# The two-sided sums of the last two conditionings, made beside the low-rank mixture and kept in memory

### What does this kernel compute?

```python
def _bi_wkv(r, k, v, w, u, time_emb):          # r = x, k = v = side input
    tf = sigmoid(sum(time_emb, -1))[:, None, None]
    decay = exp(-exp(w))[None, :] * (0.5 + 0.5 * tf[:, :, 0])
    ek = exp(minimum(k, 30.0)); ekv = ek * v
    def step(carry, x):
        a, b = carry
        ekv_t, ek_t = x
        a = a * decay + ekv_t
        b = b * decay + ek_t
        return ((a, b), (a, b))
    _, (nf, df) = lax.scan(step, init, (ekv_t, ek_t))
    _, (nb, db) = lax.scan(step, init, (ekv_t, ek_t), reverse=True)
    euk = exp(minimum(u[None, None, :] + k, 30.0))
    num = nf + nb - ekv + euk * v
    den = df + db - ek + euk
    return sigmoid(r) * (num / maximum(den, 1e-08)) * (0.8 + 0.2 * tf)
...
# block 3, for each token and each of its k = 0, 1 chosen experts
x1, x3 = x @ W1.T + low_rank1(e), x @ W3.T + low_rank3(e)
x2 = silu(x1) * x3
out = out + (x2 @ W2.T + low_rank2(x2, e)) * rw[:, k:k + 1]
...
# block 4: 16 heads over 4 groups of keys and values, 4 x 256 tokens, head size 128
q, k = rope(layernorm(q)), rope(layernorm(k))
attn = softmax(where(causal, q @ k.T / sqrt(128), -inf))
out = (attn @ v * sigmoid(gate)) @ w_o.T
...
x = x + block_n(cond_n(x, side, side, w, u, time_emb))     # n = 0 .. 7
```

### What does the change do?

- During the mixture each half now runs four jobs: first half (4,0), (4,1), (5,0), (5,1), second half (6,0), (6,1), (7,0), (7,1), in seven steps after each unit instead of four.
- The last product of the jobs of blocks 6 and 7 is written in place and stored from there to a tensor in memory (`late_factors`, 2 x 2 x 128 x 1024 floats, 2 MB). The jobs of block 7 wait for the stores of block 6 before they write the same tiles.
- The grouped attention loads the factor of block 6 into buffer 2 at its start and that of block 7 into buffer 0 when it turns to its second group of weights. Its side steps on VectorE and ScalarE are gone.

```diff
@@ -23,6 +23,7 @@
 SLOT = (0, 1, 0, 1, 0, 1, 2, 0)
+LATE = 6, 7
@@ -96,6 +97,7 @@
         self.db = [b(f"wkv_db{i}", [P, TOK]) for i in range(2)]
+        self.late = nc.dram_tensor("late_factors", [2, CT, P, TOK], F32).ap()
         self.high = self.base
@@ -175,6 +177,8 @@
         if j:
             e.wait_ge(*k["wkv_num"].at(j))
+        if l == LATE[1]:
+            e.wait_ge(*k[f"late_stored{j % 2}"].at(16))
         e.tensor_scalar(k.euk[:, :], k.kv[:, ct, :], k.vcol("cond_u", l * CT + ct), 30.0, ALU.add, ALU.min).then_inc(k["wkv_exponent"].up(), 1)
         yield
@@ -223,7 +227,10 @@
     e.wait_ge(*k["wkv_num"].at(j + 1))
-    e.tensor_tensor(k.factors[SLOT[l]][:, ct, :], k.nb[j % 2][:, :], k.db[j % 2][:, :], ALU.mult).then_inc(k["factor_ready"].up(), 1)
+    if l in LATE:
+        e.tensor_tensor(k.nb[j % 2][:, :], k.nb[j % 2][:, :], k.db[j % 2][:, :], ALU.mult).then_inc(k["late_factor"].up(), 1)
+    else:
+        e.tensor_tensor(k.factors[SLOT[l]][:, ct, :], k.nb[j % 2][:, :], k.db[j % 2][:, :], ALU.mult).then_inc(k["factor_ready"].up(), 1)
@@ -277,7 +284,10 @@
 def condition_vector(k, e, l, h):
-    e.wait_ge(*k["factor_ready"].at(2 * l))
+    if l in LATE:
+        e.wait_ge(*k[f"load_factor{l}"].at(16))
+    else:
+        e.wait_ge(*k["factor_ready"].at(2 * l))
     e.wait_ge(*k["sigmoid"].at(2 * l + h + 1))
     e.tensor_tensor(k.XC[:, :, half(h)], k.XC[:, :, half(h)], k.factors[SLOT[l]][:, :, half(h)], ALU.mult).then_inc(k["conditioned"].up(), 1)
@@ -1728,6 +1738,19 @@
+def lora_late_sync(k, e):
+
+    for l in LATE:
+        for ct in range(CT):
+            j = 2 * l + ct - 2
+            e.wait_ge(*k["late_factor"].at(j - 2 * LATE[0] + 3))
+            e.dma_start(k.late[l - LATE[0], ct], k.nb[j % 2][:, :]).then_inc(k[f"late_stored{j % 2}"].up(16), 16)
+
+
+def late_factor_sync(k, e, l):
+    e.dma_start(k.factors[SLOT[l]][:, :, :], k.late[l - LATE[0]].rearrange("c p t -> p c t")).then_inc(k[f"load_factor{l}"].up(16), 16)
+
+
 def lora_vector(k, e):
@@ -1775,7 +1798,7 @@
     units = m.order()
     for h in range(NH):
-        background = wkv_vector(k, e, [(4 + h, 0), (4 + h, 1)])
+        background = wkv_vector(k, e, [(4 + 2 * h, 0), (4 + 2 * h, 1), (5 + 2 * h, 0), (5 + 2 * h, 1)])
         for c in range(CT):
             e.wait_ge(*k["r_spread_out"].at(6 * h + 2 * c + 2))
@@ -1799,7 +1822,7 @@
                 e.wait_ge(*k["r_spread_out"].at(6 * h + 6))
             e.tensor_tensor(m.y[i][ft % 3][:, :], m.sl[i][:, :], m.rwb[:, i, :], ALU.mult).then_inc(k["r_weighted"].up(), 1)
-            step(background, 4)
+            step(background, 7)
             if h and x == 8:
                 grouped_centre(k, e, 0)
@@ -1830,7 +1853,7 @@
         e.copy(m.rows[:, half(h)], banks[6 + h][0:18, :]).then_inc(k["r_rows_kept"].up(), 1)
     for h in range(NH):
-        background = wkv_scalar(k, e, [(4 + h, 0), (4 + h, 1)])
+        background = wkv_scalar(k, e, [(4 + 2 * h, 0), (4 + 2 * h, 1), (5 + 2 * h, 0), (5 + 2 * h, 1)])
         if h:
             e.wait_ge(*k["r_low_sum"].at(2))
@@ -2043,7 +2066,13 @@
     for i in range(2):
         quantised_chunk(k, e, i)
+    for i in range(2):
+        e.wait_ge(*k[f"late_stored{i}"].at(32))
+    late_factor_sync(k, e, 6)
+    e.wait_ge(*k["conditioned"].at(10))
     for g in range(m.KV):
+        if g == 1:
+            late_factor_sync(k, e, 7)
         if g:
             grouped_swap_sync(k, e, 2 * g - 2)
@@ -2206,7 +2235,6 @@
     m = k.grouped
-    background = wkv_vector(k, e, [(6, 0), (6, 1), (7, 0), (7, 1)])
     e.wait_ge(*k["load_g"].at(48))
@@ -2245,12 +2273,10 @@
             if s == 5 and n in (0, 1, 3, 5, 6):
                 quantised_greatest(k, e, (0, 1, 3, 5, 6).index(n))
-            if new is not None and s < 6:
-                step(background, 2)
-    grouped_last_vector(k, e, background)
-
-
-def grouped_last_vector(k, e, background):
+    grouped_last_vector(k, e)
+
+
+def grouped_last_vector(k, e):
     a = k.grouped.STEPS - 1
@@ -2286,7 +2312,6 @@
     quantised_weights(k, e, 2)
-    run_out(background)
     arrive(k, e)
@@ -2362,7 +2387,6 @@
     m = k.grouped
-    background = wkv_scalar(k, e, [(6, 0), (6, 1), (7, 0), (7, 1)], True)
     for n in range(m.PASSES - 2):
@@ -2388,14 +2412,10 @@
                         grouped_turned_out(k, e, now, 0, 1)
                 grouped_log(k, e, new)
-                if n % 2:
-                    step(background, 1)
                 grouped_root(k, e, new, 0, 2)
                 if old is None:
                     grouped_tanh(k, e, new, 2)
                 grouped_root(k, e, new, 2, m.R + 1)
-                if n % 2:
-                    step(background, 1)
             if s == 6 and now is not None:
                 grouped_normal(k, e, now, 5)
@@ -2408,11 +2428,7 @@
                 grouped_copy(k, e, new, s)
-            if new is not None and s < 6:
-                if n or s:
-                    step(background, 4 if n == 0 and s == 1 else 1 if s == 5 and n % 2 else 2)
     grouped_last_scalar(k, e)
-    run_out(background)
@@ -3643,6 +3659,7 @@
     grouped_ahead_sync(k, sync)
+    lora_late_sync(k, sync)
     lora_tensor(k, tensor)
```

### Where does the old version spend its time?

The page is one execution under the profiler, slowest core; times in us unless marked ns, Lnnn a source line. Parts: engine busy times, 40 slices in busy tenths (PEclk is TensorE's granted clock), DMA queues, the critical chain, the costliest instruction groups (busy, mean ns, idle before and its releaser), DMA issues.

```text
span 1628.1 us, 16550 instructions
## 1 busy us (share of the span) xinstructions
PE 1464.5 (90%) x5269; PEld 789.8 (49%) x5280; DVE 1202.9 (74%) x1962; ACT 890.5 (55%) x1604; POOL 371.1 (23%) x239
## 2 busy tenths in 40 slices
PE   5886999999899999988999999767888888999998
PEld 2444465577444444444555555333233333477776
DVE  8784686466476367588898988686999999656655
ACT  6454286456233123468787878476866534245443
POOL 1000432160100001000000000020489876023332
PEclk9996999999899999999999999887999999999999
DMA  4001793350400000221121212102000000111110
GB/s 136 1 1 42 266 328 129 81 108 1 155 0 0 0 16 1 73 61 56 27 74 24 77 21 83 48 1 85 0 1 0 1 1 0 55 44 45 55 44 27
DMA packets 45942, 88.18 MB, mean 54 GB/s; under 512 B 10208, under 2 KB 27552, under 8 KB 43552
## 3 DMA queue, kind: packets, MB, share of 16 engines
q1 hardware_dynamic: 40768, 61.42, 13.1%
q0 software_dynamic: 5088, 25.69, 4.5%
HBM read 70.44 MB, written 7.22 MB: 48 GB/s over the span
## 4 chain that ended last, share of the span: by engine, by line
PE 34%; DVE 9%; ACT 6%; issue 4%; POOL 4%; PEldq 1%; DMA 0%; POOLq 0%; DVEq 0%; SPq 0%; ACTq 0%; PEld 0%
PE bank L159 25%; PE bank L3282 3%; POOL s_bu L3177 3%; DVE s_bu L2997 2%; PE bank L2522 2%; PE bank L2498 1%; DVE s_bu L2992 1%; PE bank L3208 1%; DVE g_p L2169 1%; PE bank L2509 1%; DVE g_th L2188 1%; PEldq L147 1%; POOL q_t L2745 1%; DVE q_g L2727 0%; ACT g_p L2335 0%
## 5 line engine op out<-in xcount | busy, mean ns | idle before, releaser
L3177 POOL TENSOR_TENSOR s_bu<-s_rep,s_du 128x1024 f32<-128x1024 f32 x64 | 150.5, 2356 | 88.7 <-ACT s_rep L3045 52.7
L2992 DVE TENSOR_TENSOR_SCAN s_bu<-bank,s_bu 128x1024 f32<-128x1024 f32 x64 | 146.0, 2282 | 4.7 <-POOL s_bu L3177 2.7
L159 PE MATMUL bank<-e_xs,e_wsp 128*128 128x512 f32 x528 | 127.7, 391 | 0.7 <-issue 0.7
L3282 PE MATMUL bank<-s_bu,ident 128*128 128x512 f32 x256 | 123.1, 603 | 0.7 <-DVE s_dl L2949 0.2
L3061 ACT ACTIVATE bank<-s_dl,s_an 128x510 f32<-128x510 f32 x128 | 82.8, 683 | 53.1 <-DVE s_bu L2992 53.1
L2745 POOL TENSOR_TENSOR q_t<-q_t,q_g 128x704 f32<-128x704 f32 x8 | 13.7, 1718 | 429.0 <-ACT q_t L2790 429.0
L159 PEld LDWEIGHTS bank<-e_xs,e_wsp 128*128 128x128 f32 x528 | 99.0, 188 | 22.8 <-issue 1.9
L159 PE MATMUL bank<-r_am,r_b 128*128 128x512 f32 x240 | 106.0, 592 | 1.4 <-DVE r_am L1789 1.4
L1855 ACT ACTIVATE r_sl<-bank 128x512 f32<-128x512 f32 x28 | 16.7, 598 | 128.7 <-PE bank L159 128.6
L159 PE MATMUL bank<-conditioned,g_wqk 128*128 128x512 f32 x160 | 79.6, 623 | 8.0 <-ACT g_th L2360 7.8
L3392 DVE TENSOR_TENSOR e_s<-e_s,bank 128x512 f32<-128x512 f32 (+1 forms) x50 | 34.3, 686 | 68.8 <-ACT e_s L3524 68.7
(11 more groups left out here) (529 smaller groups left out, 3521.4 us busy)
## 6 DMA issues: line engine op xcount, KB each, us to landing
g_turn<-g_q SPq DMA_DIRECT2D x64, 128.0 KB, 2.3
e_wgu<-in_e_gu SPq DMA_DIRECT2D x22, 256.0 KB, 2.7
b_vw<-b_values SPq DMA_DIRECT2D x48, 64.0 KB, 3.3
e_wd<-in_e_down SPq DMA_DIRECT2D x22, 128.0 KB, 2.7
r_w<-in_r_w SPq DMA_DIRECT2D x3, 896.0 KB, 8.2
g_wqk<-in_g_qk SPq DMA_DIRECT2D x4, 640.0 KB, 4.0
g_wgv<-in_g_gv SPq DMA_DIRECT2D x4, 640.0 KB, 3.8
g_wo<-in_g_wo SPq DMA_DIRECT2D x4, 512.0 KB, 3.5
```

The lines of the kernel that those rows point to most:

```text
L159: last = e.matmul(out, lhs, rhs, start=start and n == 0, stop=stop and n == len(pairs) - 1, skip_group_check=True)
L2992: e.tensor_tensor_scan(b, flat(k.pairs[n % 2][:, :, :]), b, 0.0, ALU.mult, ALU.add).then_inc(k["s_scanned"].up(), 1)
L3177: e.tensor_tensor(m.bu[n % m.NBU][:, :, :], m.rep[:, 2 * np:2 * np + 2, :], m.du[:, et, half(h)].unsqueeze(1).to_broadcast([P, 2, HALF]), ...
L3282: summed = e.matmul(banks[6][:, :], k.ident[:, :], m.bu[(n - 1) % m.NBU][:, i, :], start=np == 0 and i == 0, stop=np == m.NP - 1 and i == ...
```

### How long did it take before?

| | |
|---|---|
| median of 3 runs | 1629.18 us (1627.47 to 1632.87) |
| profiled execution | 1629.31 us, span 1628.1 us |
| TensorE (PE) busy | 1464.5 us, 90% of the span |
| VectorE (DVE) busy | 1202.9 us, 74% |
| ScalarE (ACT) busy | 890.5 us, 55% |
| GpSimd (POOL) busy | 371.1 us, 23% |
| granted clock of TensorE, mean | 0.965 |
| low-rank mixture | about 410 to 676 us of the span |
| grouped attention | about 676 to 1046 us |

### What was expected?

TensorE was taken to bound both stages before, VectorE the mixture after. Per half 10 + 2 + 3 us, so 2 x 15 = 30 us more, less 6 us from the attention, gave 1653 us, between 1640 and 1668.

### Did it help?

Slower: a run takes 2.4% more time than it did.

The changed kernel takes 1671.32 us (median of 4 runs, 1667.54 to 1671.51), the kernel before 1629.18 us: a ratio of 1.0241 with a 95% interval of 1.0210 to 1.0272, so 42 us more. The profiled execution after took 1671.51 us, its span is 1670.1 us. The forecast was 1653 us, 1640 to 1668: the direction was right, the rise was 1.75 times the 24 us that were predicted.

The account below looks back on a forecast made before the run.

Parts of the forecast that it names:

- What bounds the two stages before, TensorE: Mixture and grouped attention: TensorE is the limit, busy 84.46 of 85 and 89.35 of 90 us, and 39.09 of 40 us.
- Two more make 99 us in a stretch of 85 ... I take 95, so 10 us more per half: Each mixture half: two added jobs make VectorE the limit; 99 us of work, taken as 95 for overlap, 10 us more.
- 2 us for held Silus: Each mixture half: some unit waits for a Silu held behind the jobs' exponentials, an estimated 2 us.
- Three microseconds per half for the steps behind the last unit: End of each mixture half: side steps run ahead of the low-rank sums TensorE waits for, an estimated 3 us.
- Six microseconds back from the attention: Grouped attention: TensorE can win only its idle time; the tanh wait and other waits of the first two passes give 6 us.
- the gain expected there: Attention's wait on the tanh, 7.8 us over two passes: should lose the one logarithm of a job standing ahead of it.
- The stores and the reloads ... land hidden: Factors stored to memory and loaded back for the attention, 2 MB each way: the transfers land hidden.
- The strongest way to the other side: Mixture grows only 12 us, attention regains 20 us through idle time and clock: 1621 us; faster by over 0.3% given 0.06.

### Why was the prediction right about the direction and wrong about the size?

The main cause of the 42 us is the mixture of experts, which grew by 52.9 us: 18.0 in each of its two halves of 14 units and 16.9 in the two transitions behind them. Seven side steps on VectorE, instead of four, now stand ahead of each product that TensorE waits for, and seven ahead of the low-rank sums, where none stood. The grouped attention returned 12.5 us. The remaining +1.6 us are the other stretches, which differ by more from one execution to another.

**What bounds the two stages before, TensorE: right.** TensorE filled 84.46 of 85 us of the mixture before, and what it lost there is in the time. With the attention's side jobs simply left out and the mixture as before, the kernel took 1615.7 us beside 1629.7, so the gain in the attention was 14 us and could not cover the mixture's loss.

**"Two more make 99 us in a stretch of 85 ... I take 95, so 10 us more per half", and 2 us for held Silus: the step that failed.** It took the longer of two engines' totals for the time of the half. VectorE's occupied time was 88.8 us from the first to the last weighting of the first half. With the last seven steps, which stand behind that, it comes to about 97 us, so the 95 was nearly right as an amount. But TensorE needs 81.5 us, neither engine was full, and the half took 99.5. The two hand work to and fro in every unit: TensorE may start a new tile only after VectorE's product for the tile two before it, and VectorE's next product waits for TensorE and the Silu. In the first half TensorE waited 7.9 us more for such products than before (8.4 instead of 0.5), ran 5.1 us longer on matmuls at the lower of its two clocks behind these waits (40 matmuls busy for 23.2 us instead of 18.1), and the last product came 4.4 us behind its Silu; that is 17.4 of the 18.0 us.

Three runs bear it out. The kernel before with its side jobs done in seven steps a unit instead of four, so by the seventh unit, and no work added, took 1645.5 us beside 1629.3: its halves grew from 81.5 to 90.0 and 88.9 us by the rate alone; the changed kernel keeps that rate for all 14 units. The changed kernel with half of the scans left out had 77.5 us of VectorE's work in the first half, less than TensorE's 81.5, and still took 91.9 us. And with ScalarE's functions of the added jobs left out the halves shrank by only 2.7 and 1.4 us, most of which can be chance, as a first half that an edit left alone differed by 3.0 us. The amount matters as a floor: in the first half 88.8 - 81.5 = 7.3 us could not be avoided, and the other 10.7 us are VectorE's own waits in the chain. That split is argued; the 10.4 us that stayed with half of the scans out agree with it. Shifting steps from units of odd number to those of even number did not win them back (97.4 and 102.2 us); a sharing-out that does was not found, and whether one exists stays open.

**Three microseconds per half for the steps behind the last unit: mis-sized.** The transitions grew by 9.3 and 7.6 us. In the first one 9.7 us of side steps, 2.4 of them a wait for ScalarE, ran between the last weighting and the low-rank sums, TensorE waited 7.56 us for these in the first transition and 5.5 us in the second, and in the first 14 matmuls then took 8.55 us instead of 6.28. With those seven steps moved behind the sums the kernel took 1649.7 us instead of 1671.3; 12.7 us of that gain lie in the transitions, 5.7 in parts that the edit doesn't touch. Of the edits that leave no work out this one took back the most.

**Six microseconds back from the attention: half of what came, 12.5 us.** TensorE's steady share rose from 39.09 to 39.98 of 40 us; the 3.9 us of idle time between the first 80 us and the last 40 of the attention, for which the sum had no term, are gone. The rest came at the start: its first 80 us hold 214 matmuls instead of 194, at a granted clock of 0.91 and 0.96 instead of 0.87 and 0.91, with 13.5 us idle instead of 15.1. The wait for the tanh was hardly touched (7.8 to 6.8 us), so the gain expected there did not come from there.

**"The stores and the reloads ... land hidden": wrong for the reloads.** The two loads of 1 MB stand in the queue ahead of the turned queries of the first pass, which landed after 6.0 instead of 3.5 us. TensorE waited 4.7 us for what VectorE makes of them. With the side jobs of the attention left out as above, leaving out the stores and the loads too took the attention from 344.4 to 340.5 us and the kernel from 1615.7 to 1611.2. No wait for the stores shows in the trace of the changed kernel.

The sum, as predicted and as measured: units 24 and 36.0, transitions 6 and 16.9, attention -6 and -12.5, the other stretches 0 and +1.6; 24 and 42.0 us. By luck the attention's larger gain hid 6.5 us of what the mixture cost beyond the forecast. The strongest way to the other side, work that fills VectorE's gaps at nearly no cost, failed on the first of these terms: the gaps were 25.89 us in 85 us of the first half, but spread over eight waits for a Silu, the longest 4.6 us.

### What carries over to other kernels?

Size side work by the slack between two hand-overs of the critical chain, not by an engine's idle total: find the instruction of the filled engine that the bound engine waits for, and count what will stand ahead of it, widest steps first. Put no side steps between the last unit of a loop and a result that the bound engine needs; drain them behind it. Freeing an engine that is 87% busy beside a full one is worth at most the full one's idle time and what its clock loses behind it (here 14 us for about 74 us of VectorE's work), so price first the place where the work goes.

### What did the runs show of the hardware?

- A short wait of TensorE can cost more than itself, and the same wait not the same each time. In the changed kernel, behind a wait of 3.68 us eight matmuls took 6.67 us instead of 3.70 and behind 2.49 us they took 5.40, while behind 2.14 us they took 3.70: the granted clock fell from its 2.4 to its 1.2 GHz level for some of them. In the kernel with the last seven steps moved behind the sums, eight matmuls took 5.40 us behind 3.69 us and 3.70 us, nothing more, behind 2.48 us. The Trainium skill (TensorE: Matmul & The Clock Gate, Part 1) says that "the default state is throttled, and activity releases the throttle"; the rows in which the clock fell behind a wait agree.
- VectorE's instructions of two inputs take longer while GpSimd adds two tiles: in the first half of the changed kernel the scans took 0.66 to 0.68 us alone, and three of them 1.68 to 1.70 us that began 0.4 us behind one of GpSimd's additions of 1.6 us. The Trainium skill (SBUF — State Buffer, SBUF: two separate sides) calls the port pair that the two share "an exclusive lock"; a scan that takes about 1 us longer beside an addition of 1.6 us agrees. GpSimd makes seven such additions a half in every kernel here. What VectorE's instructions took in the first half beyond the shortest of their shape is 5.1 us before and 6.3 us after, so this grew by little of the half's 18.0 us; what the additions cost was not tried apart.
